# 64-token attention: values of two pairs behind the scores of every second step, and a rotation's length behind the turn at the step's end

**Trace summary.** One profiled execution on the slowest core, in us unless ns is written; L12 is line 12 of the kernel. 1 busy time (PEld: TensorE's weight loads), 2 busy tenths in 40 slices (PEclk: granted clock), 3 DMA queues, 4 the chain that ended last, 5 costly groups with the idle time before them and its releaser, 6 DMA issues.

```text
span 2759.9 us, 61490 instructions
## 1 busy us (share of the span) xinstructions
PE 2608.3 (95%) x23878; PEld 1795.5 (65%) x23878; DVE 1640.8 (59%) x4295; ACT 1839.9 (67%) x4424; POOL 1028.1 (37%) x876
## 2 busy tenths in 40 slices
PE   7999999999999999999999998998998998988998
PEld 4655656559889884688888884554455664553554
DVE  6564747475455447656665666774774336755774
ACT  6676767526676671778787876875886417766775
POOL 2323324213333320545454543552553015543551
PEclk9999999999999999999999999999999999999999
DMA  1010000000000001000000003210210002101110
GB/s 59 1 44 1 14 4 7 4 9 2 3 2 2 2 2 57 25 2 2 2 2 2 2 2 126 49 36 20 62 44 8 24 14 68 47 20 37 48 39 16
DMA packets 35411, 63.13 MB, mean 23 GB/s; under 512 B 11542, under 2 KB 15670, under 8 KB 34102
## 3 DMA queue, kind: packets, MB, share of 16 engines
q1 hardware_dynamic: 35126, 59.21, 7.8%
HBM read 23.62 MB, written 1.15 MB: 9 GB/s over the span
## 4 chain that ended last, share of the span: by engine, by line
PE 76%; DVE 8%; ACT 8%; issue 3%; SPq 3%; POOL 1%; DMA 1%; DVEq 0%; POOLq 0%; ACTq 0%
PE bank L807 65%; PE bank L1052 6%; PE bank L1189 3%; SPq L772 3%; ACT work L1339 1%; ACT work L1446 1%; PE bank L893 1%; ACT squared L1317 1%; ACT bank L1315 1%; DVE work L1635 1%; ACT squared L1311 1%; DMA work<-work 1%; DVE centered L1566 1%; POOL work L2009 1%; ACT work L1307 1%
## 5 line engine op out<-in xcount | busy, mean ns | idle before, releaser
L1765 DVE TENSOR_REDUCE low<-bank 128x1 f32<-128x512 f32 (+22 forms) x512 | 292.9, 573 | 294.5 <-PE bank L807 292.9
L1307 ACT ACTIVATE low<-bank 128x512 f32<-128x512 f32 (+3 forms) x544 | 434.4, 920 | 0.9 <-PE bank L1052 0.9
L807 PE MATMUL bank<-table_keys,halves 128*128 128x512 f32 (+3 forms) x1536 | 416.5, 379 | 2.6 <-ACT low L1400 2.5
L807 PEld LDWEIGHTS bank<-work 128*64 128x64 f32 (+4 forms) x4192 | 248.4, 144 | 203.0 <-issue 150.1
L807 PE MATMUL bank<-work 128*64 128x128 f32 (+6 forms) x4192 | 343.1, 294 | 38.9 <-DVE work L1859 20.4
L1400 ACT ACTIVATE low<-bank,low 128x512 f32<-128x512 f32 (+23 forms) x384 | 225.0, 586 | 231.3 <-DVE low L1765 226.0
L1960 POOL TENSOR_TENSOR halves<-squared,const 128x512 fp32r<-128x512 f32 x128 | 135.7, 1060 | 507.3 <-PE bank L807 507.3
L1307 ACT ACTIVATE work<-bank 128x512 f32<-128x512 f32 (+4 forms) x389 | 199.2, 538 | 130.5 <-PE bank L807 68.3
L807 PEld LDWEIGHTS bank<-table_keys,halves 128*128 128x128 f32 x1536 | 243.5, 190 | 42.2 <-issue 11.9
L1446 ACT ACTIVATE work<-work 128x192 f32<-128x192 f32 (+1 forms) x512 | 218.7, 431 | 38.4 <-DVE work L1852 38.4
L2009 POOL TENSOR_TENSOR work<-work 128x768 f32<-128x768 f32 x128 | 187.7, 1467 | 138.4 <-DVE work L1863 138.4
(11 more groups left out here) (203 smaller groups left out, 5385.9 us busy)
## 6 DMA issues: line engine op xcount, KB each, us to landing
work<-work SPq DMA_DIRECT2D x512, 64.0 KB, 2.0
slot<-in_wW SPq DMA_DIRECT2D x4, 1605.5 KB, 6.6
slot<-in_wA SPq DMA_DIRECT2D x4, 837.0 KB, 6.0
table_low<-embv_padded SPq DMA_DIRECT2D x2, 1536.0 KB, 6.3
table<-in_dft SPq DMA_DIRECT2D x1, 3072.0 KB, 11.7
slot<-in_wE SPq DMA_DIRECT2D x2, 584.0 KB, 3.7
squared<-in_x SPq DMA_DIRECT2D x4, 256.0 KB, 5.9
shifted<-embv_padded SPq DMA_DIRECT2D x2, 512.0 KB, 8.3
```

Of the source, the lines that this page charges most:

```text
L807: return pe.matmul(o, l, r, start=start, stop=stop)
L1307: return act.activation(dst, src, ACT.Identity)
L1765: dve.tensor_reduce(out=NBR[:, t.G % 4:t.G % 4 + 1], in_=bank[t.G % 2][:, 0:score_columns(t)], axis=AX.X, op=ALU.max, negate=True).then_in ...
```

**Starting point.**

| what | value |
|---|---|
| median of 3 runs | 2755.65 us (2753.82 to 2778.35) |
| profiled execution, its own time | 2761.87 us |
| span of the profiled execution | 2759.9 us |
| mean granted TensorE clock | 0.986 |
| TensorE matmuls busy (PE) | 2608.3 us, 95% |
| TensorE weight loads busy (PEld) | 1795.5 us, 65% |
| ScalarE busy (ACT) | 1839.9 us, 67% |
| VectorE busy (DVE) | 1640.8 us, 59% |
| GpSimd busy (POOL) | 1028.1 us, 37% |
| TensorE's share of the chain that ended last | 76% |

**Computes.**

```python
q = l2norm(q) * qs
k = l2norm(k) * ksc
q, k = rotary_xpos(q, k)      # q*cos*scale + rotate_half(q)*sin*scale, and so on
...
bq = q.reshape(b, h, w, WINDOW, d) * QK_SCALE
bk, bv = (look_around(bk), look_around(bv))     # the window before and the own one
sim = jnp.einsum('bhwid,bhwjd->bhwij', bq, bk)
mask = (i < j) | (i > j + WINDOW) | (j == -1)
sim = jnp.where(mask, -jnp.finfo(sim.dtype).max, sim)
attn = jax.nn.softmax(sim, axis=-1)
out = jnp.einsum('bhwij,bhwjd->bhwid', attn, bv)
...
x = x + o @ wo
```

**Patch.** The values of two pairs (all four blocks of a head pair) are computed together in every second step, directly behind the scores, four steps after the scores of the first of the two. The turned weights get four buffers in place of two. The copy of the heads (`w_heads`) follows the exponentials in the same step, and waits for the tile's own semaphore. The length of a rotation goes from ahead of the scaling to the end of the step, behind the turn.

```diff
--- before.py
+++ after.py
@@ -373,19 +373,17 @@
                 if j < len(pairs):
                     lane, i, hp = pairs[j]
                     add("w_scores", c=lane, i=i, hp=hp)
+                if j >= 4 and j % 2 == 0:
+                    lane, i, hp = pairs[j - 4]
+                    held = add("w_values", c=lane, i=i, hp=hp, u=first + j - 4)
                 if r < C * lane_items:
                     rotate(r)
                 if j < len(pairs):
+                    lane, i, hp = pairs[j]
                     add("w_exps", c=lane, i=i, hp=hp)
-                if 2 <= j <= len(pairs) + 1:
-                    lane, i, hp = pairs[j - 2]
-                    if i == 0:
-                        held = add("w_values", c=lane, i=i, hp=hp, u=first + j - 2)
-                    else:
-                        add("w_values_on", c=lane, i=i, hp=hp, u=first + j - 2, tile=held)
-                        add("w_heads", c=lane, hp=hp, tile=held)
-                if r < C * lane_items:
-                    length(r)
+                if j >= 4 and j % 2 == 0:
+                    lane, i, hp = pairs[j - 4]
+                    add("w_heads", c=lane, hp=hp, tile=held)
                 if lane_items <= r - 2 < C * lane_items:
                     scale(r - 2)
                 if j < len(pairs):
@@ -396,6 +394,8 @@
                 if 1 <= j <= len(pairs):
                     lane, i, hp = pairs[j - 1]
                     add("w_turn", c=lane, i=i, hp=hp)
+                if r < C * lane_items:
+                    length(r)
                 if c and at == 2:
                     add("w_out", c=c - 1)
                 if 0 < c < C and at == 2:
@@ -600,7 +600,7 @@
         VW = carve(2, NT, T)
         R1, RS, R2 = carve(3, T), carve(3, T), carve(3, T)
         PW = carve(3, 4, 256)
-        TW = carve(2, 2, T)
+        TW = carve(4, 2, T)
         AW = carve(PAIRS, T)
         small_w = carve(4, 12)
 
@@ -1190,26 +1190,20 @@
                                                 PW[:, s.n % 3, 2 * u + a, blk * P:(blk + 1) * P], ident)
                     last.then_inc(tile_full, 1)
 
-            def head_values(s, o):
-                pe.wait_ge(sem("w_turned_act"), s.u + 1)
-                pe.wait_ge(sem("w_turned_dve"), s.u + 1)
-                for u in range(2):
-                    i = s.i + u
+            def w_values(s):
+                if s.hp == 0:
+                    pe.wait_ge(sem("w_v_copied"), NT * (s.u // 8 + 1))
+                pe.wait_ge(sem("w_turned_act"), s.u + 2)
+                pe.wait_ge(sem("w_turned_dve"), s.u + 2)
+                o = take(s.k)
+                for i in range(NT):
                     for blk in range(0 if i else 1, 2):
                         for a in range(2):
                             h = 2 * s.hp + a
                             last = mm(o[a * 64:(a + 1) * 64, i * P:(i + 1) * P], VW[:, s.c % 2, i - 1 + blk, h * 64:(h + 1) * 64],
-                                      TW[:, s.u % 2, u, (2 * a + blk) * P:(2 * a + blk + 1) * P],
+                                      TW[:, (s.u + i // 2) % 4, i % 2, (2 * a + blk) * P:(2 * a + blk + 1) * P],
                                       start=(blk == (0 if i else 1)), stop=(blk == 1))
-                return last
-
-            def w_values(s):
-                if s.hp == 0:
-                    pe.wait_ge(sem("w_v_copied"), NT * (s.u // 8 + 1))
-                head_values(s, take(s.k)).then_inc(tile_full, 1)
-
-            def w_values_on(s):
-                head_values(s, tile_of(s.tile.k)).then_inc(sem("w_valued"), 1)
+                last.then_inc(tile_full, 1)
 
             def w_out(s):
                 pe.wait_ge(sem("w_heads_copied"), PAIRS * (s.n + 1))
@@ -1448,14 +1442,13 @@
 
             def turned_columns(s, u, bank_):
                 v, lo = "p (a b t) -> p a b t", 0 if s.i + u else 1
-                return (TW[:, s.n % 2, u].rearrange(v, a=2, b=2)[:, :, lo:2, :], bank_[:, :].rearrange(v, a=2, b=2)[:, :, lo:2, :])
+                return (TW[:, s.n % 4, u].rearrange(v, a=2, b=2)[:, :, lo:2, :], bank_[:, :].rearrange(v, a=2, b=2)[:, :, lo:2, :])
 
             def w_turn(s):
                 copy(*turned_columns(s, 0, full(s.k))).then_inc(sem("w_turned_act"), 1)
 
             def w_heads(s):
-                act.wait_ge(sem("w_valued"), s.n + 1)
-                copy(AW[:, s.hp, :], tile_of(s.tile.k)[:, :]).then_inc(sem("w_heads_copied"), 1)
+                copy(AW[:, s.hp, :], full(s.tile.k)[:, :]).then_inc(sem("w_heads_copied"), 1)
 
             def w_mlp(s):
                 for j in range(HT_W):
@@ -1856,7 +1849,7 @@
 
             def w_turn(s):
                 o = full(s.k + 1)
-                dve.tensor_copy(TW[:, s.n % 2, 1], o[:, :]).then_inc(sem("w_turned_dve"), 1)
+                dve.tensor_copy(TW[:, s.n % 4, 1], o[:, :]).then_inc(sem("w_turned_dve"), 1)
 
             def w_weigh(s):
                 dve.wait_ge(sem("w_exp"), s.n + 1)
```

More of the change, by code:

```diff
@@ L1291, in _ @@
                          w_rotate=w_rotate, w_length=w_length, w_value=w_value, w_scores=w_scores, w_turn=w_turn,
-                         w_values=w_values, w_values_on=w_values_on, w_out=w_out, w_mlp=w_mlp, h_kernels=h_kernels,
+                         w_values=w_values, w_out=w_out, w_mlp=w_mlp, h_kernels=h_kernels,
                          h_project=h_project, h_turn=h_turn, h_forward=h_forward, h_inverse=h_inverse, h_out=h_out)
```

**Effect.** Run time went up by 0.72%.

The changed kernel takes 2780.24 us (median, 2776.59 to 2789.25, 14 runs), the kernel before 2760.25 us in runs on the same chips: ratio 1.0072, 95% interval 1.0059 to 1.0085, some 20 us slower. The profiled execution's span is 2779.0 us, against 2759.9 us.

The account below looks back on a forecast made before the run. It took TensorE as dense in the changed stage. 29 us gained by fewer shape changes, against some 36 us of new waits, made 7 us slower: 2762 us, within 2733 to 2795.

Parts of the forecast that it names:

- the late rotation: In even steps the rotation starts some 1.7 us later, behind values of two pairs; square, exps, reciprocal and weighing follow it.
- its sum: Losses at turns in half of the pairs and at output projections, some 36 us, against 29 us gained: 7 us slower.
- Three changes of weight shape fewer: On TensorE, shape changes fall from eight to five in two steps: 0.6 us gained, 29 us over some 48 pairs of steps.
- The turn waits about 1 us for the weighing: In step pairs without value projections, TensorE's turn waits about 1 us for GpSimd's weighing; with two projections it doesn't wait.
- 1 us in half of the pairs: Count of the turn's waits for the weighing: about 1 us lost in half of the pairs of steps.
- The output projection waits 1.2 us: Following its last heads in the same step behind the exps, it waits a further 1.2 us or so, at eight to twelve places.
- The other side: Weighing comes earlier, in the engines' slack; most of the 29 us stays, 2728 us; chance of over 1% faster 0.19.

**Why the prediction was right or wrong.**

It said 2762 us, 7 us slower, in a range of 2733 to 2795; the kernel came out 20 us slower (ratio 1.0072, 1.0059 to 1.0085). The direction held, and so did the idea that TensorE pays for fewer changes of shape with waits. But the loss is nearly three times the forecast; most of the turn's waits do not come from the late rotation that the prediction blamed for them, and two losses were not in its sum.

**Main cause.** In every second step the values of two pairs now stand on TensorE ahead of the rotation (the projection that makes q or k of the next lane), which makes it 1.6 us late (2.42 us from the start of the scores to the rotation, where it was 0.75 to 0.85). On ScalarE its square, the exponentials and the copy of the heads follow in a fixed order, so all of them are late, and TensorE, the engine that bounds these lanes, waits for them. In the second lane of the first layer its listed waits rose from 0.39 to 3.56 us, while its matmul time fell by only 1.34 us (the lane took 47.75 us, before 45.96). Two runs each undo one link. With the rotation put ahead of the values the kernel took 0.9983 of the time before; with the exponentials put ahead of the square in those steps, TensorE's order left as it is, 0.9998. In the second and third lanes of the four layers, where the granted clock was 1.00 in every trace, the change cost 13.0 us (365.1 to 378.1), and these two edits took all of it back (363.2 and 362.8 us). The other 6 us of the two profiles lie in lanes and stretches that hold other work or ran at another clock; for them a cause is only argued.

**Three changes of weight shape fewer are worth 0.6 us per two steps, 29 us in all.** The 0.6 was right where nothing waits: two steps of equal work took 10.26 us against 10.81. As matmul time only 17.3 us of the 29 showed in the three lanes of each layer that have rotations (the first lanes not quite at the same clock), and 11.8 us in the whole kernel. A wait costs more than its listed idle time, and the difference is booked as matmul time: the five waits of one lane, 3.56 us as listed, took about 4.35 us from start to start.

**The turn waits about 1 us for the weighing in pairs without value projections, because the weighing hangs on the late rotation.** The size was right, 24.1 us in the lanes with rotations where "1 us in half of the pairs" makes 24. So was the place within the second lane: 1.04 us at the first such turn, and none in the steps between, which have projections. In the second and third lanes looked at it is 0.45 to 1.51 us, in the first lanes up to 2.04. The reason was right only for a small part: with the rotation put ahead of the values 20.3 of the 24.1 us stayed. That the size agrees is in part luck. What sets the other waits was not tested by itself. The length's move alone brought 8.6 us of such waits in these lanes and the grouping of the values alone 4.0; together they brought 24.1.

**The output projection waits 1.2 us at eight to twelve places.** It waited 0.86 to 0.99 us at eight, 7.7 us in all. It is no loss of its own: with the rotation earlier, or with the exponentials earlier, the wait vanished though the projection stayed where it was. With the norm's scale alone one step later the ratio was 1.0006; with the output projection, the shift and the norm's mean one step later as well it was 0.9939.

**What the sum left out.** First, the scale of the norm that runs in the same steps. The prediction didn't look at what moving the length does to ScalarE: its logarithm and exponential now come at the end of step 6, directly ahead of the norm's, and the square of step 7 waits behind all four. That cost TensorE listed waits of 0.70, 0.38 and 0.45 us in a lane, of which 0.24 us were left when the norm's scale alone was moved to step 7. This brought the ratio from 1.0072 to 1.0006, and gave back 7.6 of the 13.0 us in the second and third lanes. Second, the last lane of each layer, which has no rotations. The sum put it at nothing. It took 1.0 us longer at the same clock (28.49 and 28.50 us in the third and fourth layer, against 27.50 and 27.47), and 2.2 where the granted clock was 0.94 in place of 1.00, 6.5 us in all. In the third layer the 1.0 us arises in the first two steps, 9.59 against 8.59 us from the first weighing to the scores behind the output projection: they now hold the values of two pairs in place of one, and their first turn waits 1.92 us where 0.53 and 0.17 us of wait stood before. The pairs of steps behind take 7.12 and 7.07 us, before 7.13 and 7.06. Their turns wait 1.09 and 1.02 us, but values had waited 0.80 us twice before, and from the scores of a pair to its turn are 5.18 us in both kernels: here that chain sets the pace, and fewer changes of shape bring nothing.

**The other side: the weighing comes earlier, 2728 us.** It did not come earlier: in the pair looked at it started 6.46 us after its scores, against 5.32 before.

**The two halves.** With the length's move alone the kernel took 1.0007 of the time before (0.9985 to 1.0029). With the values' grouping alone, the length where it was, it took 1.0205: the length then follows its own rotation and waits 0.69 us for the square in between in nearly every step (107 waits for a square and 83.5 us, against 28 and 24.5 us in the changed kernel). Before the change the values of one pair stood between the two and covered it.

How much of the 20 us each wait holds can't be told to the microsecond. Putting the rotation ahead, putting the exponentials ahead, and moving the norm's scale each bring the whole kernel back to about the time before, so what they give back overlaps; and which stretches run at a lower clock differs from run to run of different kernels (below).

**What to carry to other kernels.**

Before joining two blocks of work on the busiest engine, list what the engine does between each producer and its consumer (rotation and length, weighing and turn) and what every other engine has queued behind the operation that gets later: an engine in fixed order passes a delay on to work that has nothing to do with it. Move the neighbours on the other engines along with it; here that was worth more than the change itself, which went from 0.7% slower to 0.6% faster with the lane's output projection, shift and norm one step later. Look at each part of a stage for what sets its pace: where the chain from scores to turn does (5.18 us before and after, in the last lanes), cheaper work on the busy engine gains nothing. And measure a wait from start to start, as the listed idle time is only part of what it costs.

**What the runs showed of the hardware.**

The granted clock moves the bill around. The same 28 value matmuls at the end of a layer, after the same wait of 0.83 us, in the changed kernel in the first layer and in the fourth:

```profile
1884.98 1.75 PE L807 MATMUL bank<-work 128*64 128x128 f32 x28 [0.83 <-ACT work L1301]
```

```profile
2726.21 3.26 PE L807 MATMUL bank<-work 128*64 128x128 f32 x28 [0.83 <-ACT work L1301]
```

1.75 us at a granted clock of 1.00 (2.4 GHz) and 3.26 us at 0.50 (1.2 GHz). Both follow a last lane in which TensorE kept waiting; the stretch from the last weighing of the first layer to the first of the second had a granted clock of 1.00 and took 72.03 us, and before the change 0.93 and 75.34 us. From the last layer's last weighing to the end it was the other way: 0.89 and 56.26 us, before 0.96 and 51.52. The stretches outside the lanes thus moved by -3.6 to +4.7 us each and by 1.4 us in sum. Differences of a few us in one profile of this kernel are of that size, so the main cause rests on the second and third lanes, which ran at 1.00 in every trace. The 20 us themselves are no matter of the clock: in executions with a mean granted clock of 0.986 the changed kernel took 2777.6 to 2782.1 us (four runs) and the kernel before 2757.0 to 2763.8 us (six runs beside the experiments).
